# Extra matmuls of ones ahead of the first score tile and the first adapter weights

## The diff under test

Before the waits of the first score tile, TensorE waits until the adapter scores of the first half of the queries have been read, and then runs 32 matmuls of ones (128x128 by 128x128, bfloat16) into that free bank. Between the wait for the bank and the wait for the scaled weights of the first adapter transposes it runs 16 more. Nothing else is changed.

```diff
-WARM = {"x0": 50, "router0": 12, "router1": 10}
+WARM = {"rows": 32, "weights": 16, "x0": 50, "router0": 12, "router1": 10}
...
                 if i == 0:
                     if g == 0:
+                        pe.wait_ge(S("adapter_shifted"), 1)
+                        warm(WARM["rows"], YT_AT)
                         pe.wait_ge(S("qst_ld"), 16 * len(TERMS))
...
                     if what in ("at", "ao"):
                         adapter_free(what, n)
                         if what == "at":
+                            if n == 0:
+                                warm(WARM["weights"], YT_AT)
                             adapter_weights(n)
                         else:
                             adapter_out(n)
```

## What the kernel has to compute

```python
qkv = einsum('btc,oc->bto', x, w_attn); q, k, v = split(qkv)   # 32 heads of 16
q, k = rope(q), rope(k)
y = softmax(causal(q @ k.T / sqrt(16))) @ v
ak, av = the keys and values of adapter_wte (10 x 512), by the same w_attn
y = y + gating[0] * (softmax(q @ ak.T / sqrt(512)) @ av)
x = layernorm(x + y @ w_proj.T)
base_out = x @ base_w.T + base_b
combine = normalised top-2 of softmax(x @ router_w.T)          # 16 experts
delta = einsum('bse,bsr,eor->bso', combine, x @ A.T, B)        # rank 64
out = layernorm(x + base_out + 0.5 * delta)
```

## Where the time went without the edit

| | |
|---|---|
| time, median of 3 | 203.87 us (203.06 to 203.92) |
| profiled execution's own time | 202.04 us |
| span of its slowest core (core 7) | 200.3 us |
| spans of the 8 cores | 197.6, 195.0, 194.9, 195.3, 199.6, 193.5, 199.8, 200.3 us |
| mean granted clock, cores 0 to 7 | 0.928, 0.965, 0.954, 0.956, 0.924, 0.945, 0.924, 0.929 |
| busy on core 7 | TensorE 175.4 us (88%), VectorE 140.8, GpSimd 106.3, ScalarE 93.8 |
| chain that ended last | TensorE 45%, VectorE 26%, GpSimd 9%, DMA 6% |

### One profiled run, no edit

One profiled execution on the slowest core, in us unless ns is written; L12 is line 12 of the kernel. 1 busy time (PEld: TensorE's weight loads), 2 busy tenths in 40 slices (PEclk: granted clock), 3 DMA queues, 4 the chain that ended last, 5 costly groups with the idle time before them and its releaser, 6 DMA issues.

```text
span 200.3 us, 4331 instructions; the slowest of 8 cores (193.5 to 200.3 us)
## 1 busy us (share of the span) xinstructions
PE 175.4 (88%) x1708; PEld 127.7 (64%) x1708; DVE 140.8 (70%) x357; ACT 93.8 (47%) x179; POOL 106.3 (53%) x122
## 2 busy tenths in 40 slices
PE   7999999597688995469999999999988999899960
PEld 7988898485366882126656656666544778687850
DVE  0363999999999777294468998998406668734484
ACT  3548446324504421243547887887888702050100
POOL 1336995379977747350127498898951610034400
PEclk9999999999999999555569999999999999699998
DMA  4999930040986999996000997700602000000011
GB/s 139 241 272 371 280 94 0 0 157 0 224 201 205 205 259 273 332 232 174 0 0 5 244 279 144 215 3 0 189 27 52 5 0 3 2 0 0 0 52 54
DMA packets 11508, 24.70 MB, mean 123 GB/s; under 512 B 2768, under 2 KB 2976, under 8 KB 10400
## 3 DMA queue, kind: packets, MB, share of 16 engines
q1 hardware_dynamic: 11488, 24.43, 44.7%
HBM read 19.97 MB, written 4.46 MB: 122 GB/s over the span
## 4 chain that ended last, share of the span: by engine, by line
PE 45%; DVE 26%; POOL 9%; DMA 6%; ACT 5%; issue 5%; SPq 3%; POOLq 0%; ACTq 0%
PE ps L1143 8%; PE ps L1108 7%; DMA wq_raw<-in_wqT 6%; PE ps L281 6%; PE ps L283 5%; PE ps L282 5%; PE ps L1158 5%; DVE swap L734 4%; DVE swap L739 3%; DVE swap L732 3%; ACT pt L656 3%; POOL qst L452 3%; DVE turn L731 3%; DVE wvl L837 2%; POOL pt L425 2%
## 5 line engine op out<-in xcount | busy, mean ns | idle before, releaser
L656 ACT ACTIVATE pt<-ps 128x480 f32<-128x480 f32 (+1 forms) x80 | 42.2, 558 | 23.6 <-PE ps L1143 22.6
L791 DVE CUSTOM_DVE_ANT_0 ps<-ps,cmask 128x128 f32<-128x128 f32 (+3 forms) x64 | 30.4, 509 | 8.7 <-PE ps L1108 7.1
L425 POOL TENSOR_SCALAR_AFFINE_SELECT pt<-pt 128x128 f32<-128x128 f32 x64 | 18.2, 316 | 31.1 <-ACT pt L656 31.1
L1143 PE MATMUL ps<-qst,kst 112*128 112x224 bf16 (+7 forms) x256 | 28.4, 242 | 3.2 <-POOL qst L452 3.2
L1158 PE MATMUL ps<-pt,vb 128*32 128x32 f32 (+7 forms) x512 | 27.1, 295 | 1.8 <-POOL pt L425 1.1
L793 DVE TENSOR_REDUCE mx<-ps 128x1 f32<-128x512 f32 x32 | 21.4, 688 | 8.9 <-PE ps L1108 7.6
L1143 PEld LDWEIGHTS ps<-qst,kst 112*128 112x128 bf16 x256 | 17.3, 102 | 13.6 <-issue 10.9
L1108 PE MATMUL ps<-kst,qst 96*32 96x512 bf16 (+3 forms) x288 | 23.7, 367 | 1.2 <-issue 0.7
L1158 PEld LDWEIGHTS ps<-pt,vb 128*32 128x32 f32 x512 | 13.6, 110 | 9.0 <-POOL pt L425 2.6
L452 POOL TENSOR_TENSOR qst<-rows,dmask 16x1024 bf16<-16x1024 f32 x8 | 15.4, 1923 | 0.9 <-POOL kst L406 0.2
L431 POOL TENSOR_TENSOR parts<-swap,parts 128x1024 bf16<-128x1024 f32 x5 | 11.7, 2340 | 6.9 <-ACT parts L556 6.9
(11 more groups left out here) (169 smaller groups left out, 397.8 us busy)
## 6 DMA issues: line engine op xcount, KB each, us to landing
kst<-k_parts_d SPq DMA_DIRECT2D x24, 256.0 KB, 7.8
k_parts_d<-parts SPq DMA_DIRECT2D x4, 768.0 KB, 7.3
x_raw<-in_xT SPq DMA_DIRECT2D x8, 256.0 KB, 7.4
wbl_raw<-in_B_T SPq DMA_DIRECT2D x2, 1024.0 KB, 6.3
qst<-q_parts_d SPq DMA_DIRECT2D x6, 256.0 KB, 4.9
wk_raw<-in_wkT SPq DMA_DIRECT2D x4, 256.0 KB, 7.0
wq_raw<-in_wqT SPq DMA_DIRECT2D x1, 1024.0 KB, 12.0
cs<-in_cs SPq DMA_DIRECT2D x1, 1024.0 KB, 13.8
```

What stands on the lines that cost most here:

```text
L425: gp.affine_select(out=blk, in_=blk, compare_op=ALU.is_ge, fill=0.0, base=SHARE - 1, pattern=[[0, HG], [SHARE, QB]], channel_multiplier=-1 ...
L656: act.activation(dst, src, ACT.Exp, scale=float(HD) ** -0.5).then_inc(S("exp_done"), 1)
L791: last = ve.tensor_tensor_reduce(blk, blk, cmask[:, BANK - nk * P:], 1.0, NEG, ALU.add, ALU.max, m[:, 0, qb:qb + 1])
L1143: last = pe.matmul(out[:, col:col + WIDTH[kb]], kst[a % KST_BUFS][0:KX, h, P * kb:P * (kb + 1)], qst[0:KX, h, a, QB * kb:NQ], start=True, ...
```

## Forecast, written ahead of the run

The prediction took TensorE at half clock to bound core 7's opening group. The matmuls remove no work; earlier clock recovery gives 203.9 less 5 us, 199.0 us, between 194.5 and 204.2.

## Measured

New time over old: 0.9931, so faster.

The changed kernel took 203.95 us (median of 20 runs, 200.63 to 211.09), the kernel before 203.87 us (median of 20, 203.06 to 204.93). Its ratio to the kernel before is 0.9931 (95% interval 0.9906 to 0.9956). So the 0.7% flatters the change: over all runs it spread the time and did not lower the median, where a gain of 2.4% was forecast. The profiled execution took 201.47 us.

A forecast was written before the change was run, and what follows sets the result against it.

The forecast's parts named there:

- the 3.2 us wait for GpSimd: TensorE idle from 78.9 to 82.10 us before the first score tile; the 32 matmuls take 1.9 us inside it.
- the 16 cost nothing, or 0.4 us: Ahead of the adapter weights: 16 matmuls take 0.95 us, or 1.9 us at half clock, against a 1.54 us hole.
- a denser stretch ahead of 90 us: Opening group, if the clock still falls: second warm-up lets core 7 recover as early as core 1, about 5 us.
- the first hole: TensorE idle before the first score tile, 78.9 to 82.10 us, where its granted clock falls to half.
- the fall would be prevented: Opening group, if the clock holds: the 14 us from 88.3 to 102 shrink towards 8, gaining 5 to 7 us.
- the second hole: TensorE's 1.54 us hole at 86.77 us, where VectorE's scaled weights for the adapter are late.
- Later groups are dense on TensorE and keep what is won: Groups after the opening one: TensorE is dense there, so the opening's gain of about 5 us stays.
- one late core takes most of the gain away: Whole kernel: its time is the slowest core's, so one core recovering the clock late takes most of the gain.

## Looking back

### Why the prediction missed the size of the gain

The main cause: of the two groups of matmuls only the 16 ahead of the adapter weights win anything, and the 32 ahead of the first score tile take it back. The 16 by themselves, with TensorE's instruction list kept as long as before by a shorter warm-up at the start, took the kernel to 197.96 us against 203.32 us of the kernel before beside it, ratio 0.9692 (0.9636 to 0.9748).

- With the 32 added, two kernels lose that gain. With both groups and the list as long as before the kernel took 204.01 us, ratio 0.997 (0.9916 to 1.0024), 6.1 us more than with the 16 alone, of which about 1 us is put down to that experiment's shorter warm-up. With both groups, the whole warm-up and a list longer by one whole fetch it took 204.08 us, ratio 0.9987 (0.9942 to 1.0031). With the 32 alone and such a list it took 204.05 us, ratio 1.0022 (0.9981 to 1.0064).
- The longer instruction list, 48 matmuls and 48 weight loads, takes part of it back where the 32 are absent. With the 16 and a list made as long as the changed kernel's by small matmuls in early holes it took 202.12 us, ratio 0.9835 (0.9724 to 0.9947), on few runs: about half the gain. What the list costs in the changed kernel is not shown, as the kernel with both groups was no faster where nearly all its holes were gone.

Point by point:

- That the 32 matmuls take about 1.9 us, fit into the 3.2 us wait for GpSimd and delay nothing was right: 1.96 us on the slowest core, and a hole of 1.41 us was left. That the 16 cost nothing, or 0.4 us, held with the 16 alone: on its slowest core they took 1.78 us at half clock, and the transposes behind them started at once.
- That a denser stretch ahead of 90 us lets all cores recover the clock as early as the best ones, worth about 5 us, was right for the 16 alone. With the 16 alone the half-clock stretch was 6.8 to 10.2 us on all eight cores, against 10.2 to 23.9 us before, and the median fell by 5.4 us. (The stretch that the prediction read as lasting to 102 us on core 7 lasted to 103.5 us; that changes nothing.) The Trainium skill, page "TensorE: Matmul & The Clock Gate", section "What's actually happening", says that activity releases the clock and idling gates it; the trace agrees in direction.
- The prediction counted both groups as help: where the first hole was filled, the fall would be prevented and 5 to 7 us won. This is the step that failed, and the one that made the forecast wrong. The clock got through the first hole, but fell in a later one on every core: at 83.1 to 84.7 us on seven and at 89.1 us on the eighth. The fall at 89.1 is the costly one: it puts the whole half-clock stretch on the adapter matmuls, where TensorE has no slack. That core's first two groups took 26.5 us against 20.9 to 22.4 us on the others, and it set the end. With both groups and the list as long as before, three of eight cores fell at 90 to 92 us and stayed at half clock for 13.7 us, and two that fell at 84 us stayed for 20.5 us.
- The prediction took the second hole as 1.5 us at most, since VectorE sets it. On the core that kept its clock it was 2.52 us behind the 16 matmuls: everything ahead ran sooner, GpSimd began to spread the next row terms at 85.49 us, 0.2 us ahead of VectorE's multiplication by the gate, where on the slowest core before it began 0.5 us behind it (87.96 us), and the multiplication took 1.74 us instead of 0.25 us. That this is a wait for GpSimd is read from the ends, 60 ns apart, and from the order: over all eight kernels profiled, the multiplication was long on the 12 cores where GpSimd began first, all of them with the 32 matmuls, and short on the other 52. It wasn't tried by itself.
- "Later groups are dense on TensorE and keep what is won" failed as well. Groups 2 to 5 (from the first score tile of group 2 to that of group 6) took 31.3 to 31.4 us on all eight cores before, and 32.6 us on the mean core and 35.5 us on the worst after. TensorE stood still there for 0.3 to 2.1 us at a time, waiting for no semaphore, the longer the further it had got when the next 16,384 bytes of instructions were fetched (that it had run out of them is read from this order, not shown), and on two cores the clock then fell for 3.4 us. The list made longer by early small matmuls, with the opening group as it was, brings the same holes: 0.3 to 2.0 us on five of six cores, ratio 1.012 (1.0008 to 1.0233).
- That one late core takes most of the gain away was right, and it is why the mean core won and the time did not. Over all runs, 71 of 160 core spans of the changed kernel are over 199 us, against 99 of 152 of the kernel before beside the first experiments, and 2 of 40 with the 16 alone. Nearly half is too many when the slowest of eight counts.

The measured 203.95 us lies inside the range of 194.5 to 204.2 us, near its slow end, but the gain of 5 us did not come. The forecast of 199.0 us was a fair price for the 16 matmuls, set on the whole change. What stays open is what makes the clock return after 6.8 us on one core and after 20.5 us on the next with the same program. The two losses also don't simply add, as the kernel with both groups and nearly no holes shows.

### What to carry to other kernels

In this kernel a filler matmul paid ahead of a dense stretch, with the clock already at half, and not where it only postponed the fall; try each place by itself, since two good-looking places together can be worth less than one. Count the instructions that fillers add to TensorE's list: they move every later fetch of instructions, and this kernel, which had no such holes, got them 40 us behind the edit. Taking as many away elsewhere kept them off, but for one of 0.4 us and one of 0.7 us. With a metric of the slowest of eight cores, read the spans of all cores over many runs, as one profile of one core hides whether a loss is rare.

### What the runs showed that was not expected

- A longer instruction list goes with a longer time by itself. 96 instructions more in early holes gave a ratio of 1.012 (1.0008 to 1.0233), on few runs.
- The wait for the second keys differs much from profile to profile, with their load unchanged: at most 2.3 us before, 3.2 us with the 16 alone and the list as before, 3.7 us with both groups and 256 instructions more, 3.95 us with the 16 and the list of the changed kernel. What sets it was not tried.
- The granted clock has a third value here. In the profile of the changed kernel it was 0.81 from about 14 us on all eight cores, for 11 to 15 us; the first score tile came 0.8 us later on the mean core than in the profile of before, which has none of it. In the kernel with the longer list alone cores 0 and 1 had it from 66 to 82 us and, after their stretch at half clock, from 95 and 92 us to the last 6 us (groups of 9.0 us instead of 7.8). The Trainium skill, page "TensorE: Matmul & The Clock Gate", section "Seeing it yourself", tells of a limiter that takes a whole die to 13/16; the value agrees, but here two cores of a die had it while the other two stood at full clock.
